# First layer's Q weights loaded after the third row tile of x, first Q products one round later

**Trace summary.** The page is one execution under the profiler, slowest core; times in us unless marked ns, Lnnn a source line. Parts: engine busy times, 40 slices in busy tenths (PEclk is TensorE's granted clock), DMA queues, the critical chain, the costliest instruction groups (busy, mean ns, idle before and its releaser), DMA issues.

```text
span 2030.6 us, 23978 instructions; the slowest of 8 cores (1833.3 to 2030.6 us)
## 1 busy us (share of the span) xinstructions
PE 1838.4 (91%) x8294; PEld 852.5 (42%) x8440; DVE 898.3 (44%) x1671; ACT 710.6 (35%) x1092; POOL 191.1 (9%) x243
## 2 busy tenths in 40 slices
PE   2999999639999799999999999999999996799997
PEld 1444444215444354545444444444444443544443
DVE  4899997981112553643243224322224447321112
ACT  4899994482321151122221113200000006513210
POOL 2222221101100410000000000000010000100002
PEclk9999999959999899988888888888888886688887
DMA  9877774656775894001000106642380002633335
GB/s 265 268 234 236 235 238 93 115 130 109 111 114 84 187 237 75 1 1 42 11 32 1 42 1 125 109 68 42 59 148 1 0 1 96 208 61 66 62 62 83
DMA packets 70645, 205.78 MB, mean 101 GB/s; under 512 B 4288, under 2 KB 4352, under 8 KB 70528
## 3 DMA queue, kind: packets, MB, share of 16 engines
q0 software_dynamic: 39424, 93.86, 27.7%
q1 hardware_dynamic: 31104, 110.38, 16.4%
HBM read 229.12 MB, written 33.82 MB: 129 GB/s over the span
## 4 chain that ended last, share of the span: by engine, by line
PE 74%; ACT 9%; DVE 5%; DMA 4%; issue 3%; ACTq 3%; DVEq 1%; SPq 0%; POOL 0%; POOLq 0%
PE v_h1ps L1108 12%; PE v_h2ps L1122 12%; PE mlp_a L1819 7%; PE mlp_a L1831 7%; PE ab_bank L1644 6%; PE ab_bank L1682 3%; ACT scr_s L464 3%; PE mlp_r L1846 3%; PE mlp_a L1846 3%; PE ab_bank L1596 3%; PE ab_bank L1589 3%; ACT scr_s L459 3%; PE ab_big L1570 3%; PE ab_bank L1657 3%; PE ab_bank L1539 3%
## 5 line engine op out<-in xcount | busy, mean ns | idle before, releaser
L1108 PE MATMUL v_h1ps<-m_sel_fm,m_w 128*128 128x512 bf16 (+1 forms) x1132 | 249.7, 384 | 3.7 <-DVE m_sel_fm L1006 2.2
L1122 PE MATMUL v_h2ps<-m_w,m_h1q 128*128 128x512 bf16 x1004 | 244.9, 408 | 1.4
L548 PE MATMUL yps<-ring,diag 128*128 128x512 f32 x448 | 202.4, 604 | 28.4 <-POOL diag L424 28.4
L1049 ACT ACTIVATE m_h1q<-v_h1ps,fb_s 128x512 bf16<-128x512 f32 (+1 forms) x144 | 91.9, 639 | 324.2 <-PE v_h1ps L1108 324.2
L1024 DVE SCALAR_TENSOR_TENSOR m_acc<-v_h2ps,w_sel,m_acc 128x512 f32<-128x512 f32 x96 | 72.0, 751 | 293.5 <-PE v_h2ps L1122 264.7
L1108 PEld LDWEIGHTS v_h1ps<-m_sel_fm,m_w 128*128 128x128 bf16 x1152 | 119.5, 104 | 129.2 <-issue 71.3
L1122 PEld LDWEIGHTS v_h2ps<-m_w,m_h1q 128*128 128x128 bf16 x1024 | 105.9, 103 | 139.1 <-issue 78.7
L1792 ACT ACTIVATE gate_prod<-mlp_a 128x512 bf16<-128x512 f32 x64 | 38.2, 597 | 330.1 <-PE mlp_a L1819 330.1
L632 DVE SCALAR_TENSOR_TENSOR scr_v<-ring,wvs_bc 128x1024 bf16<-128x1024 f32 x128 | 153.2, 1216 | 0.7 <-issue 0.5
L1831 PE MATMUL mlp_a<-xln_fm,wu_buf 128*128 128x512 bf16 x501 | 135.0, 436 | 2.0 <-DVE gate_prod L1755 1.0
L548 PEld LDWEIGHTS yps<-ring,diag 128*128 128x128 f32 x448 | 83.8, 192 | 125.1 <-issue 125.1
(11 more groups left out here) (288 smaller groups left out, 2328.8 us busy)
## 6 DMA issues: line engine op xcount, KB each, us to landing
ring<-x_all SPq DMA_DIRECT2D x64, 1024.0 KB, 8.4
m_w<-fW POOLq DMA_DIRECT2D x16, 2048.0 KB, 17.0
sel_dram<-m_xn SPq DMA_DIRECT2D x32, 264.0 KB, 2.3
y_dram<-x_tok SPq DMA_DIRECT2D x4, 2048.0 KB, 24.3
x_tok<-y_dram SPq DMA_DIRECT2D x16, 512.0 KB, 5.8
x_tok<-y_dram POOLq DMA_DIRECT2D x16, 512.0 KB, 5.6
out<-x_tok SPq DMA_DIRECT2D x4, 2048.0 KB, 17.7
x_tok<-x_all POOLq DMA_DIRECT2D x14, 512.0 KB, 6.4
```

Source lines behind the costliest of these rows:

```text
L548: ii = t.matmul(yps[tt % 2][:, h * 512:(h + 1) * 512], lhsT=diag_of(n), rhs=x_tile(n)[:, h * 512:(h + 1) * 512], start=(n % B == 0), stop= ...
L1049: s.activation(out=h1q[:, ft * D + r0:ft * D + r0 + w], in_=h1ps[n % 4][:, 0:w], func=AF.Gelu_apprx_tanh, bias=fb1_s[:, q * 8 + ft:q * 8 + ...
L1108: ii = t.matmul(h1ps[n % 4][:, 0:w], lhsT=w1[:, dt * D + ft * P:dt * D + (ft + 1) * P], rhs=sel_fm[:, dt * D + r0:dt * D + r0 + w], start= ...
L1122: ii = t.matmul(h2ps[m % 4][:, :], lhsT=h1q[:, ff * D + rt * P:ff * D + (rt + 1) * P], rhs=w2[:, ff * D + h * 512:ff * D + (h + 1) * 512], ...
```

**Starting point.**

| | us |
|---|---|
| time, median of 3 | 1845.5 |
| profiled execution, slowest core (its own time and span on the page) | 2030.6 |
| the same execution, core 0 (the rows below are of this core) | 1840.7 |
| cores 0 to 3 | 1833.3 to 1840.7 |
| cores 4 to 7 | 2016.7 to 2030.6 |
| page: PE busy | 1838.4 (91%) |
| page: DVE busy | 898.3 (44%) |
| page: ACT busy | 710.6 (35%) |
| page: POOL busy | 191.1 (9%) |

**Task.**

```python
def _L0_attn_a_ref(x, Wq, Wk, Wv):          # x has been layer-normed
    Q = jnp.einsum('bti,id->btd', x, Wq)
    K = jnp.einsum('bti,id->btd', x, Wk)
    V = jnp.einsum('bti,id->btd', x, Wv)
    m = jnp.einsum('btd,bt->td', K, V.sum(axis=-1))
    # scan over time: s = gamma * s + m[t], states -> S
    return S[None, :, :] * Q
...
x = x + _L0_attn_a_ref(_layernorm(x), Wq, Wk, Wv)     # this layer
x = x + _L0_ffn_ref(_layernorm(x), ...)
x = x + _L0_attn_b_ref(_layernorm(x), ...)
x = x + _L0_ffn_ref(_layernorm(x), ...)
```

**Patch.** The load of the Q weights moves into GpSimd's loop over groups, ahead of the diagonals of group 2, behind a wait for the second use of ring unit 3 (unit 11, the last of row tile 2). The Q products of tiles 0 to 3 take their transposed rows from four places of their own in `x_tok`, and are issued in the rounds of tiles 3 and 4, two in each; their evictions move likewise. From tile 4 on the order is the one before.

```diff
+NEARLY = 4
...
+        early_fm = x_tok.bitcast(BF16)
+
+        def ownfm_of(tt):
+            if tt < NEARLY:
+                return early_fm[:, 20 * D + tt * D:20 * D + (tt + 1) * D]
+            return ownfm[:, :]
...
-            g.wait_ge(sem('a_wvmm'), at('a_wvmm', 1))
-            g.dma_start(out=wq16[:, :].rearrange('p (k n) -> p k n', k=ND),
-                        in_=wD['aWq'].rearrange('(k p) n -> p k n', p=P)).then_inc(sem('a_wq'), 16)
             for gi in range(NGRP):
+                if gi == 2:
+                    g.wait_ge(sem('a_ld3'), at('a_ld3', 32))
+                    g.dma_start(out=wq16[:, :].rearrange('p (k n) -> p k n', k=ND),
+                                in_=wD['aWq'].rearrange('(k p) n -> p k n', p=P)).then_inc(sem('a_wq'), 16)
                 g.wait_ge(sem('a_coef'), at('a_coef', gi + 1))
...
                 stats(2 * tt)
                 if tt >= 1:
                     z_scale(tt - 1)
-                if tt >= 2:
-                    q_evict(tt - 2)
+                if tt >= NEARLY:
+                    q_evict(tt - 3 if tt == NEARLY else tt - 2)
                 stats(2 * tt + 1)
+                if tt == NEARLY - 1:
+                    q_evict(0)
+                if tt == NEARLY:
+                    q_evict(2)
                 own_norm(tt)
...
-                        ii = t.matmul(qps[:, h * 512:(h + 1) * 512], lhsT=ownfm[:, dt * P:(dt + 1) * P],
+                        ii = t.matmul(qps[:, h * 512:(h + 1) * 512], lhsT=ownfm_of(tt)[:, dt * P:(dt + 1) * P],
...
             for tt in range(1, NT):
                 y_rows(2 * tt - 1)
+                if NEARLY - 1 <= tt <= NEARLY:
+                    own_project(2 * (tt - NEARLY + 1))
                 own_transpose(tt - 1)
                 y_rows(2 * tt)
-                own_project(tt - 1)
+                if tt == NEARLY - 1:
+                    own_project(1)
+                elif tt >= NEARLY:
+                    own_project(tt - 1)
                 y_transpose(tt - 1)
...
             def own_evict(tt):
                 v.wait_ge(sem('a_owntr'), at('a_owntr', tt + 1))
-                if tt >= 1:
+                if tt > NEARLY:
                     v.wait_ge(sem('a_qmm'), at('a_qmm', tt))
-                v.tensor_copy(ownfm[:, :], trq[:, :]).then_inc(sem('a_ownev'), 1)
+                v.tensor_copy(ownfm_of(tt), trq[:, :]).then_inc(sem('a_ownev'), 1)
```

**Outcome.** The kernel needs nearly the same time, 0.25% more.

The changed kernel takes 1849.1 us against 1844.7 us of the kernel before in the same comparison (medians of 15 runs each). The ratio is 1.0025, 95% interval 1.0017 to 1.0032: 4.4 us slower by the medians. Medians here are of all runs, while the ratios leave out the slow executions, in which the cores of one die showed a lower granted clock and the time was some per cent longer. The profiled execution took 1849.4 us; its slowest core, core 0, spans 1847.8 us.

A forecast was written before the change was run, and what follows sets the result against it. The prediction took ScalarE to pace the first layer at 17.69 us per row tile, after early waits for x. ScalarE's lead of 8 to 9 us limits the gain: 1845.5 - 8 = 1837.5 us, between 1832 and 1846 us.

The forecast's parts named there:

- x comes earlier and ScalarE gets ahead by 8 to 10 us: First layer, from the second row tile: with the 2 MB out of x's way, ScalarE goes on 8 to 10 us earlier.
- the weights cost nothing in their new place: Q weights' load, first layer: 2 MB taken out of the early stretch of x transfers, with no cost counted later.
- GpSimd's wait holds group 2's products until 64.3 us, and TensorE makes it good: Group 2 on TensorE starts 5.6 us later, level at about 125 us, then gains 1.04 us per tile for ten tiles.
- the Q products cost nothing two rounds later: Tile 0's Q product, 3.40 us on TensorE, comes back in the rounds of tiles 3 and 4; no cost counted.
- The way to the other side that was named: Tile 2's last transfer near 70 us, diagonals 13 us late, ScalarE out of x, about 1850 us; slower given chance 0.11.

**Why the prediction was wrong.**

The measured change is 0.25% slower, where 8 us faster was forecast. The main cause is the new time of the 2 MB of Q weights. With the products in their new order and no wait ahead of group 2, the kernel took 1.0001 times the time before with the weights issued at 31 us, and 1.0026 times with them issued at 67 us. That is the whole measured ratio of 1.0025. With the weights left out, no form of the changed kernel was resolved as slower than the kernel before.

- That x comes earlier and ScalarE gets ahead by 8 to 10 us: right. The own rows of tile 1 were normed 8.3 us earlier (mean of six cores). That such a lead is worth 8 us at the end is right too, in the old order of the products: with the weights left out altogether, that order took 1836.1 us against 1844.4 us.
- That the weights cost nothing in their new place: this is the step that failed. The prediction took the 2 MB out of the early stretch and gave them no term where they went. At 45 to 50 us the DMA engines now move 37 GB/s where they moved 236 GB/s, since the ring is full and only the weights could have used them. They travel from 68 us on instead, when the ring asks for x again. The x transfers issued on core 0 at 68 to 92 us took a median of 13.9 us to land, against 7.6 us with the wait kept and the weights left out. In the changed kernel ScalarE waited 2.4 and 3.6 us for x there, and without the weights not at all. With the load and GpSimd's wait both moved behind group 3, so that TensorE was not held, the weights took 32.1 us to land on core 1 and TensorE waited 10.8 us for them. Leaving them out took the kernel without the wait from 1.0026 to 0.9985 (7.6 us) and the changed one from 1.0025 to 1.0003 (4.1 us). The Trainium skill, "DMA: Bandwidth & Descriptors", section "Queues, rings and completion order", says that each DMA engine takes turns between the queues that it has work for, a packet at a time. The traces agree as far as they go: the weights on GpSimd's queue and x on SyncE's slow each other down. An x transfer took up to 36.4 us with the weights issued among them and up to 23.8 us without. The turns themselves no run shows.
- That GpSimd's wait holds group 2's products until 64.3 us, and TensorE makes it good: right in kind, too small. The last transfer of tile 2 was issued at 58.2 us as forecast but took 9.0 us, so it landed at 67.2 us and not at 62 to 64 us, and TensorE started at 69.3 us after 10.75 us of idling. Its granted clock had fallen to 0.50 (1.2 GHz, from 2.4 GHz), and group 2 took 9.8 us where 7.1 us were counted. ScalarE's 7.7 us wait for the transposed rows had no term either: ScalarE waits in order for TensorE to have read tile 1's rows, so TensorE's lag reaches it at once and not after ten tiles. Alone, without the weights, the wait costs 0.18% (3.3 us). In the changed kernel it is not what decides: with it moved out of the way, and the weights issued at nearly the same time, the ratio stayed at 1.0026, because ScalarE then waited as long for the product of the late weights (13.4 us of waits in all in place of 13.0 us, means of six cores).
- That the Q products cost nothing two rounds later: a second term at nothing. It is true at the old time of x (ratio 1.0001) and false once x is early. Without weights and wait, the late order took 0.9985 and the old order 0.9948, 0.37% or 6.8 us apart; the first scan behind the stage starts 4.2 us apart. ScalarE, ahead of TensorE by then, stands 4.9 us for the late products (mean of six cores) and does not in the old order. So even with weights that cost nothing, the new order would have left half of the 8 us or less.
- The way to the other side that was named, the last transfer of tile 2 near 70 us and a time of 1850 us, comes close in both numbers, and x did run dry once more. But the late start of group 2 that it rests on is not what decides: with GpSimd's wait and the load moved behind group 3, so that group 2 was on time, the kernel took 1849.0 us. That its number came out is in part luck.

In the changed kernel itself ScalarE waited 8.1 us for the transposed rows and 4.9 us for x, 13.0 us in place of the 8.5 us for x before (means of six cores). That is the loss of 4.4 us. The waits do not come off one by one: whichever is taken away, another on the same lead takes part of its place. So the loss can't be divided among the three causes by one sum. With TensorE kept busy through the gap, at a clock of 1.00 on seven of the eight cores, the ratio was 1.0021, which its interval does not tell from 1.0025.

**What to carry to other kernels.**

A load that is moved has to be priced in its new place as well: look for the stretch where the DMA engines pause, and ask who waits for the load's landing there and what it slows down. A full ring makes such a pause (37 GB/s here in place of 236), and a load taken out of it wastes it. Where an in-order engine has got ahead, work put off for it becomes the next wait; and where several waits guard the same lead, taking away the one that the trace shows can leave the time as it is, so test them one by one and together.

**What the runs showed of the hardware.**

- TensorE's granted clock: in the changed kernel, on core 0, it went to 0.50 during the 10.75 us of idling and was 0.54 in the stretch 70 to 75 us, with TensorE at work again, and 1.00 from 75 us. With products without use put into the gap, all but its last 2.41 us was filled on core 0. The clock still fell after work had come back: 1.00 at 65 to 70 us, 0.66 at 70 to 75 us. Group 2 took 8.80 us there, against 7.11 us on core 3, whose gap was 0.71 us. The row is of core 0; the columns at the end are granted clock, DMA share and GB/s:

```profile
70.00:75.00 5.00, 5.00 (x9) 2.01 (x8) 1.83 (x6) 4.93 (x11) 3.42 (x8) 0.66 1.00 154
```

- One 2 MB load of weights took 18.0 to 24.7 us from issue to landing on the eight cores of the changed kernel (issued at 65.3 to 67.8 us, with TensorE behind and few x transfers asked for). It took 28.0 to 32.1 us with TensorE not held (issued at 65.6 to 69.0 us, with x transfers back to back), on the same queue and with the same pattern. The number says more about its company than about the load.
- The company pays as well. Of the x transfers issued at 68 to 92 us, the median landing on each of six cores was 6.8 to 7.6 us with no weights and no wait, and 15.6 to 17.9 us in the kernel with the weights issued at 67 us and TensorE not held.
